# One bank at a time: twelve pieces of the expert weights' folds between the operations of the last batch

## The chip, the cores and the metric

The kernel runs on one core of a Trainium2 chip. The metric is the time of one execution on the device in microseconds (us); of several executions the median is taken. A core has a matrix engine (TensorE, PE in the rows), a vector engine (VectorE, DVE), a scalar engine (ScalarE, ACT), a general one (GpSimd, POOL) and a queue that issues transfers (SyncE, SP). Each engine works off its own list of instructions in order; they wait for each other by counting semaphores. TensorE writes its results to PSUM, eight banks of 128 x 512 float32; ScalarE and VectorE read them there.

## The reference

`x` and `ctx` are 32 batches of 128 rows by 128 columns. Two gated layers follow each other. The first has attention with 16 heads of width 64 from `x` to `ctx`, added to `x` with a gain, and a feed-forward part with a gate; the second has attention with 16 heads of width 8, and a mixture of 8 experts of which each row uses two. Each expert's three weights have a low-rank (LoRA) part of rank 16:

```python
def _lora_in(xf, W, b, A, B):
    base = jnp.einsum('td,ehd->teh', xf, W)
    low = jnp.einsum('ter,ehr->teh', jnp.einsum('td,erd->ter', xf, A), B)
    return base + low + b
```

A layer norm (mean and variance of each row) comes ahead of every part. All arithmetic of the reference is float32.

## The kernel before, in words

The kernel is one program of five stages, each a block with a barrier at its end: preparation, first attention, first feed-forward, second attention, experts. A float32 factor is held as two float16 parts: a high half (a copy on ScalarE) and a low half (what the copy lost, a subtraction on VectorE from the same PSUM bank); a product is three float16 products, high by high, high by low and low by high (`product`, lines 112 to 116).

The first attention runs over the 32 batches, with `step(b, par)` for each engine as a written order: `project_t`, `project_v`, `rough` and `turn_peak` prepare batch b+1 while `scores`, `times_v`, `turn_o` and `output` finish batch b (lines 871 to 968 for TensorE). For each of four groups of heads `scores` fills bank 4 or 5, ScalarE makes two exponentials (`exps`), GpSimd the low half of the probabilities (line 613), `times_v` multiplies with V into bank 6, VectorE divides (`norm`, lines 754 to 763), `turn_o` transposes the result into bank 7, ScalarE copies its high half (`hi_o`), VectorE subtracts for the low half (`lo_o`). `output` multiplies the eight blocks with the output weights into bank 7; VectorE adds the residual (line 774) and takes the row statistics (line 779); GpSimd makes mean and scale of them (`layer_norm`). The feed-forward stage begins with `normalize` on VectorE (line 1159), which waits for GpSimd's norm of the last batch, and a transpose on TensorE (line 1223).

The last batch (b = 31) prepares no next one, and banks 0 to 3 are then free. There the kernel folds the experts' weights: `fold_experts(which)` (line 936) for the first up-projection, the second, and the down-projection. It transposes 16 blocks of 128 x 128 (line 955) into banks 0 to 3, four to each, and adds a LoRA product of 16 rows to each block (line 959); a float32 product is two passes in the records, so there are 32. The LoRA operands of bank q lie on rows 32q to 32q + 15, so they use the q-th of four strips of 32 rows of the array. In the LoRA loop q runs fastest: neighbouring products go to four strips and four banks. ScalarE then copies the four banks to float16 (`hi_experts`, line 664) and VectorE subtracts (`lo_experts`, line 785), in blocks of four as well; the next fold waits for all four (`e_hi`, `e_lo`). `expert_targets(n)` (line 207) says which bank goes where; n counts 0 to 11, four to a fold.

Of the kernel before, what the change touches and what calls it, by code (L numbers as in the profile page):

```python
# [40 lines left out]
R = 16  # L41
# [4 lines left out]
def gated_layers(nc, x, ctx, mask, g_xattn, g_ffn, wq0, wk0, wv0, wo0, w_r, w_k, w_v, mu_r, mu_k,  # L46
# [3 lines left out]
    with ExitStack() as whole:  # L50
# [478 lines left out]
        with ExitStack() as att:  # L529
# [95 lines left out]
            @block.scalar  # L625
            def _(act):
                def hi_turned(a, par, kept=0):
                    act.wait_ge(turn_done, a + 1)
                    ahead(act, ctx_kept[par], kept)
                    act.activation(xcT[:, par, 0, :], TURN[:, 0:2 * P], ACT.Copy).then_inc(turn_hi, 1)  # L630

                def hi_peak(a, par):
                    act.wait_ge(peak_turned, a + 1)
                    act.activation(peakT[0:H, par, :], TURN[0:H, 0:P], ACT.Copy).then_inc(peakT_hi, 1)

                def hi_t(a, par, g):
                    act.wait_ge(proj_done, 6 * a + g + 1)
                    act.activation(t_s[:, par, 0, HG * g:HG * g + HG, :].rearrange("p h q -> p (h q)"),  # L638
                                   bank[1 + g % 2][:, :], ACT.Copy).then_inc(proj_hi, 1)

                def hi_v(a, par, j):
                    act.wait_ge(proj_done, 6 * a + G + j + 1)
                    act.activation(v_s[:, par, 0, 8 * j:8 * j + 8, 0:D0],
                                   bank[1 + j][:, :].rearrange("p (h d) -> p h d", d=D0), ACT.Copy).then_inc(proj_hi, 1)

                def exps(b, g):
                    n = G * b + g
                    act.wait_ge(score_done, n + 1)
                    ahead(act, problo_done, n - 1)
                    ahead(act, pv_done, n - 1)  # L650
                    act.activation(prob[:, g % 2, :], bank[4 + g % 2][:, :], ACT.Exp, scale=float(D0) ** -0.5)  # L651
                    act.activation(prob_hi[:, g % 2, :], bank[4 + g % 2][:, :], ACT.Exp, scale=float(D0) ** -0.5)\  # L652
                       .then_inc(exp_done, 1)

                def hi_o(b, g):
                    act.wait_ge(oturn_done, G * b + g + 1)
                    act.activation(oT[:, 0, 2 * g:2 * g + 2, :].rearrange("p c q -> p (c q)"),
                                   OUTB[:, 0:2 * P], ACT.Copy).then_inc(oturn_hi, 1)

                def hi_experts(which):  # L660
                    for n in range(4 * which, 4 * which + 4):
                        act.wait_ge(e_filled, n + 1)
                        to, src = expert_targets(n)
                        act.activation(to[0], src, ACT.Copy).then_inc(e_hi, 1)

                def step(b, par, kept=0, first=False, after=2):

                    a, ap = b + 1, 1 - par
                    if after >= 1:
                        hi_t(a, ap, 0)  # L670
                    exps(b, 0)
                    if not first:
                        hi_o(b - 1, 2)
                    if after >= 1:
                        hi_t(a, ap, 1)
                    if not first:
                        hi_o(b - 1, 3)
                    exps(b, 1)
                    if after >= 1:
                        hi_t(a, ap, 2)  # L680
                    exps(b, 2)
                    hi_o(b, 0)
                    if after == 0:
                        hi_experts(0)
                    if after >= 1:
                        hi_t(a, ap, 3)
                    exps(b, 3)
                    if after == 0:
                        hi_experts(1)
                    if after >= 2:  # L690
                        hi_turned(b + 2, par, kept)
                    if after >= 1:
                        hi_v(a, ap, 0)
                    hi_o(b, 1)
                    if after >= 1:
                        hi_peak(a, ap)
                        hi_v(a, ap, 1)

                hi_turned(0, 0)
                for g in range(G):  # L700
                    hi_t(0, 0, g)
                act.wait_ge(blanks_ready, 3)
                hi_v(0, 0, 0)
                hi_v(0, 0, 1)
                hi_turned(1, 1)
                hi_peak(0, 0)
                step(0, 0, 16, first=True)
                with act.Fori(0, QUADS) as i:
                    for j in range(1, 5):
                        step(4 * i + j, j % 2, 32 * i + 16 * (j // 2) + 16)  # L710
                step(B - 3, 1, 16 * (B // 2 - 1))
                step(B - 2, 0, after=1)
                step(B - 1, 1, after=0)
                hi_experts(2)
                hi_o(B - 1, 2)
                hi_o(B - 1, 3)

            @block.vector
            def _(dve):
# [45 lines left out]
                def lo_o(b, g):  # L765
                    dve.wait_ge(oturn_hi, G * b + g + 1)
                    cs = slice(2 * g, 2 * g + 2)
                    dve.tensor_tensor(oT[:, 1, cs, :].rearrange("p c q -> p (c q)"), OUTB[:, 0:2 * P],
                                      oT[:, 0, cs, :].rearrange("p c q -> p (c q)"), ALU.subtract).then_inc(oturn_lo, 1)
# [8 lines left out]
                    dve.wait_ge(res_done, b + 1)  # L778
                    dve.bn_stats(stat[:, bass.ds(b, 1), :], xs[:, bass.ds(b, 1), :]).then_inc(stat_done, 1)

                def lo_experts(which):
                    for n in range(4 * which, 4 * which + 4):
                        dve.wait_ge(e_hi, n + 1)
                        to, src = expert_targets(n)
                        dve.tensor_tensor(to[1], src, to[0], ALU.subtract).then_inc(e_lo, 1)

                def step(b, par, first=False, after=2):
                    a, ap = b + 1, 1 - par
# [22 lines left out]
                    if after >= 1:  # L811
                        maxima(a, 2)
                    lo_o(b, 0)
                    if after == 0:
                        lo_experts(0)
                    if after >= 1:
                        lo_t(a, ap, 3)
                        maxima(a, 3)
# [3 lines left out]
                        lo_v(a, ap, 0)  # L822
                    lo_o(b, 1)
                    norm(b, 2)
                    if after == 0:
                        lo_experts(1)
                    if after >= 1:
                        lo_peak(a, ap)
                        lo_v(a, ap, 1)
# [17 lines left out]
                        step(4 * i + j, j % 2)  # L847
                step(B - 3, 1)
                step(B - 2, 0, after=1)
                step(B - 1, 1, after=0)  # L850
                norm(B - 1, 3)
                lo_experts(2)
                lo_o(B - 1, 2)
                lo_o(B - 1, 3)
                residual(B - 1)
                statistics(B - 1)

            @block.tensor
            def _(pe):
# [73 lines left out]
                    pe.transpose(OUTB[:, 0:P], o[:, 0:P], ident[:, :])  # L933
                    pe.transpose(OUTB[:, P:2 * P], o[:, P:2 * P], ident[:, :]).then_inc(oturn_done, 1)

                def fold_experts(which):

                    pe.wait_ge(up_loaded[which], 16)
                    ahead(pe, e_hi, 4 * which)
                    ahead(pe, e_lo, 4 * which)  # L940

                    def of(q, i):
                        to = bank[q][:, i * P:(i + 1) * P]
                        rows = slice(32 * q, 32 * q + R)
                        if which == 2:
                            e, c = 4 * (i // C) + q, i % C
                            return (to, w2_s[:, e, c * P:(c + 1) * P], a2_s[rows, i // C, c * P:(c + 1) * P],
# [1 line left out]
                        w, a, bT = ((w1_s, a1_s, bb1_T), (w3_s, a3_s, bb3_T))[which]  # L949
                        return to, w[:, 4 * i + q, :], a[rows, i, :], bT[rows, i, :]  # L950

                    for q in range(4):
                        for i in range(4):
                            to, w, _, _ = of(q, i)
                            pe.matmul(to, w, ident[:, :], start=(i == 0), stop=False, is_transpose=True)
                    for i in range(4):
                        for q in range(4):
                            to, _, a, bT = of(q, i)
                            last = pe.matmul(to, a, bT, start=False, stop=(i == 3))
                            if i == 3:  # L960
                                last.then_inc(e_filled, 1)

                def output(b):
                    pe.wait_ge(oturn_lo, G * b + G)
# [5 lines left out]
                def step(b, par, ctx_count=0, first=False, after=2):  # L970
# [10 lines left out]
                    scores(b, par, 1)  # L981
                    if not first:
                        turn_o(b - 1, 3)
                    if after == 0:

                        pe.wait_ge(lora_loaded, LORA)
                        pe.wait_ge(proj_lo, 6 * B)
                        pe.wait_ge(peakT_lo, B)
                        fold_experts(0)
                    if after >= 1:  # L990
                        project_t(a, ap, 2)
                        rough(a, ap, 1)
# [3 lines left out]
                    scores(b, par, 2)  # L996
                    turn_o(b, 0)
                    times_v(b, par, 1)
                    if after == 0:
                        fold_experts(1)  # L1000
                    if after >= 1:
                        project_t(a, ap, 3)
                        rough(a, ap, 2)
# [5 lines left out]
                        project_v(a, ap, 0)  # L1009
                    turn_o(b, 1)  # L1010
                    times_v(b, par, 2)
                    if after == 0:
                        fold_experts(2)
                    if after >= 1:
                        project_v(a, ap, 1)
                        turn_peak(a, b + 3 if after >= 2 else B)
# [14 lines left out]
                        step(4 * i + j, j % 2, 32 * i + 16 * (j // 2) + 32)  # L1031
                step(B - 3, 1, 16 * (B // 2))
                step(B - 2, 0, after=1)
                step(B - 1, 1, after=0)
                turn_o(B - 1, 2)
                times_v(B - 1, 1, 3)
                turn_o(B - 1, 3)
                output(B - 1)


# [1080 lines left out]
```

## Time and profile before

| | us |
|---|---|
| median of the runs | 1083.59 (1081.6 to 1084.03) |
| the profiled execution | 1080.78 |
| its span, first to last instruction | 1079.0 |
| TensorE busy / VectorE / ScalarE / GpSimd | 966.6 / 813.8 / 659.5 / 568.7 |
| mean granted TensorE clock over the span | 0.942 of full speed |

The profiled execution is one run of the program; times inside it are counted from its first instruction. A row of a timeline gives the start and the length of an instruction, or of several of one kind that follow each other (xN), and in brackets how long the engine had been idle before it and what ended that. Lengths of neighbouring instructions on one engine overlap by a little. The granted clock has two levels here, 1.00 (2.4 GHz) and 0.50 (1.2 GHz).

### The profile page before, as it was taken

What the parts mean: (1) busy time and instruction counts of PE and PEld (TensorE: products, weight loads), DVE (VectorE), ACT (ScalarE), POOL (GpSimd) and SP (SyncE); (2) the same over time, 40 slices, a digit from 0 to 9 for tenths busy, and PEclk for the clock granted to TensorE, in tenths of its full rate; (3) what the DMA queues carried; (4) which work ended last, traced back from release to release, by engine and by line L of the source; (5) the groups of instructions that cost most, each with busy time, mean ns of one, the idle gap of its engine ahead of it and who ended that gap; (6) DMA issues with size and microseconds to landing.
All of it is one profiled execution on the core that took longest, in us unless ns stands there. A gap on an engine that the chain in (4) does not pass through costs nothing. (4 is left out here: it accounts for less than half of the span.)

```text
span 1079.0 us, 34558 instructions
## 1 busy us (share of the span) xinstructions
PE 966.6 (90%) x12081; PEld 677.0 (63%) x12081; DVE 813.8 (75%) x2015; ACT 659.5 (61%) x1320; POOL 568.7 (53%) x879
## 2 busy tenths in 40 slices
PE   3599999999999999957649999999759999999997
PEld 3477787777878877745515555555436666666665
DVE  6588888888888888734637888887547777778775
ACT  3377676777777767523417777776636666566664
POOL 5245545555555555411626677787825555555554
PEclk8699999999999999957959999999969999999999
DMA  8400000000000000002000000000000000000000
GB/s 202 131 12 13 10 10 10 10 12 12 10 10 10 10 10 8 5 1 80 0 16 16 17 17 15 15 17 16 3 1 2 12 11 11 10 0 10 10 10 11
DMA packets 39921, 21.03 MB, mean 19 GB/s; under 512 B 20470, under 2 KB 36396, under 8 KB 39852
## 3 DMA queue, kind: packets, MB, share of 16 engines
q1 hardware_dynamic: 37660, 18.59, 6.7%
q10 hardware_dynamic: 2192, 1.51, 0.5%
q8 instruction: 45, 0.74, 0.3%
q14 instruction: 24, 0.20, 0.1%
HBM read 12.74 MB, written 2.10 MB: 14 GB/s over the span
## 5 line engine op out<-in xcount | busy, mean ns | idle before, releaser
L613 POOL TENSOR_TENSOR prob_lo<-prob,prob_hi 128x512 f16<-128x512 f32 x128 | 148.1, 1157 | 195.6 <-ACT prob_hi L652 195.6
L1837 POOL TENSOR_TENSOR g_s<-g,g_s 128x512 f16<-128x512 f32 x128 | 145.4, 1157 | 140.6 <-ACT g_s L1870 140.6
L1383 POOL TENSOR_TENSOR pr_lo<-pr,pr_hi 128x512 f16<-128x512 f32 x128 | 144.0, 1157 | 71.4 <-ACT pr_hi L1450 71.4
L651 ACT ACTIVATE prob<-bank 128x512 f32<-128x512 f32 x128 | 76.3, 596 | 91.4 <-PE bank L910 89.9
L1969 DVE SCALAR_TENSOR_TENSOR g<-bank,cols,silu 128x512 f32<-128x512 f32 x128 | 94.0, 748 | 41.6 <-ACT silu L1863 22.7
L1863 ACT ACTIVATE silu<-bank,cols 128x512 f32<-128x512 f32 x128 | 86.7, 684 | 59.0 <-PE bank L116 58.1
L1449 ACT ACTIVATE pr<-bank 128x512 f32<-128x512 f32 x128 | 80.6, 630 | 37.3 <-PE bank L1671 36.0
L114 PE MATMUL bank<-xcT,qk 128*128 128x128 f16 x512 | 95.0, 223 | 8.7 <-DVE v_s L746 7.6
L1870 ACT ACTIVATE g_s<-g 128x512 f16<-128x512 f32 x128 | 79.8, 628 | 33.0 <-DVE g L1969 21.2
L114 PE MATMUL bank<-zT,up 128*128 128x512 f16 x256 | 97.7, 381 | 0.0
L116 PE MATMUL bank<-zT,up 128*128 128x512 f16 x256 | 97.5, 381 | 0.0
L115 PE MATMUL bank<-zT,up 128*128 128x512 f16 x256 | 97.5, 381 | 0.0
L751 DVE TENSOR_REDUCE peak<-bank 128x4 f32<-128x512 f32 x128 | 87.5, 684 | 11.4 <-PE bank L890 11.4
L115 PE MATMUL bank<-xcT,qk 128*128 128x128 f16 x512 | 94.5, 222 | 0.0
L116 PE MATMUL bank<-xcT,qk 128*128 128x128 f16 x512 | 94.4, 222 | 0.0
L114 PE MATMUL bank<-down,g_s 128*128 128x128 f16 x512 | 89.2, 219 | 4.5 <-POOL g_s L1837 4.5
L1979 DVE SCALAR_TENSOR_TENSOR acc<-bank,gate,acc 128x128 f32<-128x128 f32 x256 | 72.0, 344 | 27.2 <-PE bank L116 26.5
L739 DVE TENSOR_TENSOR t_s<-bank,t_s 128x512 f16<-128x512 f32 x128 | 87.1, 680 | 4.3 <-ACT t_s L638 4.3
L115 PE MATMUL bank<-down,g_s 128*128 128x128 f16 x512 | 89.1, 219 | 0.0
L116 PE MATMUL bank<-down,g_s 128*128 128x128 f16 x512 | 89.1, 219 | 0.0
L638 ACT ACTIVATE t_s<-bank 128x512 f16<-128x512 f32 x128 | 77.7, 607 | 15.6 <-PE bank L116 15.6
L1526 DVE TENSOR_REDUCE peak_rows<-bank 128x4 bf16<-128x512 f32 x128 | 82.6, 688 | 4.0 <-PE bank L1645 4.0
(295 smaller groups left out, 3339.4 us busy)
## 6 DMA issues: line engine op xcount, KB each, us to landing
xs<-x SPq DMA_DIRECT2D x4, 512.0 KB, 10.9
ctx_in<-ctx SPq DMA_DIRECT2D x32, 64.0 KB, 1.8
ctxT<-xcT SPq DMA_DIRECT2D x32, 64.0 KB, 2.0
q_slots<-q_all SPq DMA_DIRECT2D x32, 64.0 KB, 1.9
x_out<-acc SPq DMA_DIRECT2D x8, 256.0 KB, 2.3
w_s<-L_ffn_W SPq DMA_DIRECT2D x1, 1024.0 KB, 10.3
k_groups<-k_all SPq DMA_DIRECT2D x32, 32.0 KB, 1.9
wv_s<-L_xattn_w_v ACTq DMA_DIRECT2D x1, 512.0 KB, 5.4
```

The lines of the kernel that those rows point to most:

```text
L114: pe.matmul(to, left[0], right[0], start=start, stop=False)
L115: pe.matmul(to, left[0], right[1], start=False, stop=False)
L116: return pe.matmul(to, left[1], right[0], start=False, stop=stop)
L613: pool.tensor_tensor(prob_lo[:, par, :], prob[:, par, :], prob_hi[:, par, :], ALU.subtract).then_inc(problo_done, 1)
L739: dve.tensor_tensor(t_s[:, par, 1, hs, :].rearrange("p h q -> p (h q)"), bank[1 + g % 2][:, :], t_s[:, par, 0, hs, :].rearrange("p h q -> ...
L751: dve.tensor_reduce(peak[:, HG * g:HG * g + HG], ROUGH[:, :].rearrange("p (h k) -> p h k", k=P), AX.X, ALU.max).then_inc(peak_done, 1)
L1383: pool.tensor_tensor(pr_lo[:, g, :], pr[:, g, :], pr_hi[:, g, :], ALU.subtract).then_inc(c_lo, 1)
L1449: act.activation(pr[:, g, :], SCORE1[g][:, :], ACT.Exp, scale=float(D1) ** -0.5)
L1526: dve.tensor_reduce(peak_rows[:, :, i], ROUGH1[i % 2][:, :].rearrange("p (g k) -> p g k", k=P), AX.X, ALU.max).then_inc(c_max, 1)
L1837: pool.tensor_tensor(g_s[:, e % 2, c, 1, :], g32[:, c, :], g_s[:, e % 2, c, 0, :], ALU.subtract).then_inc(g_lo, 1)
L1863: act.activation(silu[:, c, :], H1B[c][:, :], ACT.Silu, bias=b1_col[:, C * e + c:C * e + c + 1]).then_inc(silu_done, 1)
L1969: dve.scalar_tensor_tensor(out=g32[:, c, :], in0=H3B[c][:, :], scalar=b3_col[:, C * e + c:C * e + c + 1], in1=silu[:, c, :], op0=ALU.add, ...
```

## The change

The three folds become twelve pieces of one bank each (`expert_piece(n)`), and `step(31)` is written out for TensorE, ScalarE and VectorE with the pieces, their copies and their subtractions one by one between the other operations. A piece makes its four transposes and then its four LoRA products, all into one bank. It waits until the copy and the subtraction of the piece four before it are done. Its first lines and TensorE's new order:

```diff
-                def fold_experts(which):
+                def expert_piece(n):
...
+                    which, q = divmod(n, 4)
+                    if q == 0:
+                        pe.wait_ge(up_loaded[which], 16)
+                    ahead(pe, e_hi, n - 3)
+                    ahead(pe, e_lo, n - 3)
+                    rows = slice(32 * q, 32 * q + R)
...
-                    for q in range(4):
-                        for i in range(4):
-                            to, w, _, _ = of(q, i)
-                            pe.matmul(to, w, ident[:, :], start=(i == 0), stop=False, is_transpose=True)
                     for i in range(4):
-                        for q in range(4):
-                            to, _, a, bT = of(q, i)
-                            last = pe.matmul(to, a, bT, start=False, stop=(i == 3))
-                            if i == 3:
-                                last.then_inc(e_filled, 1)
+                        to, w, _, _ = of(i)
+                        pe.matmul(to, w, ident[:, :], start=(i == 0), stop=False, is_transpose=True)
+                    for i in range(4):
+                        to, _, a, bT = of(i)
+                        last = pe.matmul(to, a, bT, start=False, stop=(i == 3))
+                    last.then_inc(e_filled, 1)
...
-                step(B - 1, 1, after=0)
+                scores(B - 1, 1, 0)
+                pe.wait_ge(lora_loaded, LORA)
+                pe.wait_ge(proj_lo, 6 * B)
+                expert_piece(0)
+                expert_piece(1)
+                turn_o(B - 2, 2)
+                times_v(B - 2, 0, 3)
+                expert_piece(2)
+                scores(B - 1, 1, 1)
+                expert_piece(3)
+                turn_o(B - 2, 3)
+                expert_piece(4)
+                expert_piece(5)
+                times_v(B - 1, 1, 0)
+                output(B - 2)
+                expert_piece(6)
+                scores(B - 1, 1, 2)
+                expert_piece(7)
+                turn_o(B - 1, 0)
+                times_v(B - 1, 1, 1)
+                expert_piece(8)
+                scores(B - 1, 1, 3)
+                expert_piece(9)
+                turn_o(B - 1, 1)
+                times_v(B - 1, 1, 2)
+                expert_piece(10)
                 turn_o(B - 1, 2)
                 times_v(B - 1, 1, 3)
                 turn_o(B - 1, 3)
+                expert_piece(11)
                 output(B - 1)
```

ScalarE's and VectorE's orders for the last batch (`hi_expert(n)` is one copy, `lo_expert(n)` one subtraction; they stand in for the calls in blocks of four):

```diff
+                exps(B - 1, 0)
+                hi_expert(0)
+                hi_o(B - 2, 2)
+                hi_expert(1)
+                hi_o(B - 2, 3)
+                exps(B - 1, 1)
+                hi_expert(2)
+                hi_expert(3)
+                exps(B - 1, 2)
+                hi_expert(4)
+                hi_o(B - 1, 0)
+                hi_expert(5)
+                exps(B - 1, 3)
+                hi_expert(6)
+                hi_o(B - 1, 1)
+                hi_expert(7)
                 hi_o(B - 1, 2)
+                hi_expert(8)
+                hi_expert(9)
                 hi_o(B - 1, 3)
+                hi_expert(10)
+                hi_expert(11)
...
+                norm(B - 2, 3)
+                lo_expert(0)
+                lo_o(B - 2, 2)
+                lo_expert(1)
+                lo_o(B - 2, 3)
+                lo_expert(2)
+                norm(B - 1, 0)
+                lo_expert(3)
+                residual(B - 2)
+                statistics(B - 2)
+                norm(B - 1, 1)
+                lo_expert(4)
+                lo_o(B - 1, 0)
+                lo_expert(5)
+                lo_o(B - 1, 1)
+                lo_expert(6)
+                norm(B - 1, 2)
                 norm(B - 1, 3)
-                lo_experts(2)
+                lo_expert(7)
                 lo_o(B - 1, 2)
+                lo_expert(8)
                 lo_o(B - 1, 3)
                 residual(B - 1)
                 statistics(B - 1)
+                for n in range(9, 12):
+                    lo_expert(n)
```

## Rows read from the trace of the kernel before

**Rows 1.** Waits, 449 to 490 us: us in total, times, the longest.

```profile
PE bank L955 <- DVE up L785: 9.8, 2, 5.8
```

**Rows 2.** Stretches with busy time of each engine and the granted clock.

```profile
core 0: us, PE busy (x) PEld busy (x) DVE busy (x) ACT busy (x) POOL busy (x), PEclk, DMA share, GB/s
...
449.00:458.00 9.00, 8.30 (x132) 6.98 (x130) 3.32 (x10) 3.45 (x8) 3.25 (x6) 1.00 0.01 2
458.00:463.10 5.10, 1.31 (x12) 1.34 (x13) 3.39 (x7) 2.60 (x6) 1.15 (x1) 1.00 0.01 3
463.20:490.00 26.80, 16.21 (x146) 13.21 (x144) 7.34 (x16) 6.05 (x13) 3.12 (x11) 0.50 0.00 1
490.00:500.70 10.70, 4.50 (x32) 4.05 (x33) 3.16 (x11) 1.19 (x2) 2.18 (x11) 0.50 0.55 145
```

**Rows 3.** Timeline of TensorE, 451 to 498 us: start, length, instruction, idle before.

```profile
451.52 1.93 PE L955 MATMUL bank<-ident,w_s 128*128 128x128 f32 x16
453.38 1.17 PE L959 MATMUL bank<-bb_T,a_s 16*128 16x128 f32 x32
454.49 0.20 PE L114 MATMUL bank<-v_s,prob_hi 128*128 128x65 f16 x1
...
454.87 0.22 PE L114 MATMUL bank<-o,oT 128*128 128x128 f16 x1
...
456.21 0.38 PE L114 MATMUL bank<-t_s,xcT 128*128 128x512 f16 x1
...
457.08 0.28 PE L933 MATMUL bank<-ident,o_s 128*128 128x128 f32 x1
...
457.30 0.19 PE L114 MATMUL bank<-v_s,prob_hi 128*128 128x65 f16 x1
...
461.79 2.34 PE L955 MATMUL bank<-ident,w_s 128*128 128x128 f32 x16 [3.96 <-DVE up L785]
464.06 2.09 PE L959 MATMUL bank<-bb_T,a_s 16*128 16x128 f32 x32
...
474.87 3.65 PE L955 MATMUL bank<-ident,w_s 128*128 128x128 f32 x16 [5.82 <-DVE up L785]
478.45 2.09 PE L959 MATMUL bank<-bb_T,a_s 16*128 16x128 f32 x32
...
485.37 0.44 PE L933 MATMUL bank<-ident,o_s 128*128 128x128 f32 x1 [3.55 <-DVE oT L768]
...
486.97 0.29 PE L114 MATMUL bank<-o,oT 128*128 128x128 f16 x1 [0.94 <-DVE oT L768]
...
497.31 0.29 PE L114 MATMUL bank<-mix,xT 128*128 128x128 f16 x1 [1.47 <-DVE xT L1167]
```

**Rows 4.** Timeline of VectorE, 489 to 494 us.

```profile
489.74 0.29 DVE L774 TENSOR_TENSOR xs<-bank,xs 128x128 f32<-128x128 f32 x1 [2.83 <-PE bank L116]
...
493.55 1.12 DVE L1159 TENSOR_SCALAR f_xn<-xs,mean,rstd 128x128 f32<-128x128 f32 x4 [3.19 <-POOL xT L1093]
```

**Rows 5.** Groups of TensorE by line, 0 to 70 us: busy us, mean ns.

```profile
L500 PE MATMUL bank<-kT,qT 64*128 64x128 f32 x32 | 4.7, 420 | 0.7 <-ACT kT L365 0.7
```

**Rows 6.** Instructions of line 959, all folds: ns shortest/median/longest.

```profile
L959 PE MATMUL bank<-bb_T,a_s x96: 270/416/578, 453.4 to 480.1; 16*128 16x128 f32 x96
```

**Rows 7.** Timeline of ScalarE and VectorE, 448 to 460 us.

```profile
448.85 0.69 DVE L746 TENSOR_TENSOR v_s<-bank,v_s 128x512 f16<-128x512 f32 x1
...
451.72 0.38 ACT L657 ACTIVATE oT<-bank 128x256 f16<-128x256 f32 x1 [1.05 <-PE bank L934]
452.14 0.42 DVE L768 TENSOR_TENSOR oT<-bank,oT 128x256 f16<-128x256 f32 x1 [1.01 <-ACT oT L657]
...
457.87 0.18 DVE L758 RECIPROCAL inv<-bank 128x4 f32<-128x4 f32 x1 [0.84 <-PE bank L116]
458.09 0.42 DVE L761 TENSOR_TENSOR o_s<-bank,inv 128x256 f32<-128x256 f32 x1
...
459.16 2.48 DVE L785 TENSOR_TENSOR up<-bank,up 128x512 f16<-128x512 f32 x4
```

More of the change, by code:

```diff
@@ L658, in hi_o, with hi_expert @@
                                    OUTB[:, 0:2 * P], ACT.Copy).then_inc(oturn_hi, 1)
[L660 to L664, printed above, removed]
+                def hi_expert(n):
+                    act.wait_ge(e_filled, n + 1)
+                    to, src = expert_targets(n)
+                    act.activation(to[0], src, ACT.Copy).then_inc(e_hi, 1)
                 def step(b, par, kept=0, first=False, after=2):
@@ L682, in step @@
                     hi_o(b, 0)
-                    if after == 0:
-                        hi_experts(0)
                     if after >= 1:
@@ L687, in step @@
                     exps(b, 3)
-                    if after == 0:
-                        hi_experts(1)
                     if after >= 2:
@@ L712, in _ @@
                 step(B - 2, 0, after=1)
-                step(B - 1, 1, after=0)
-                hi_experts(2)
+                exps(B - 1, 0)
[14 more added lines that the diff above has]
+                hi_expert(7)
                 hi_o(B - 1, 2)
+                hi_expert(8)
+                hi_expert(9)
                 hi_o(B - 1, 3)
+                hi_expert(10)
+                hi_expert(11)
             @block.vector
@@ L779, in statistics, with lo_expert @@
                     dve.bn_stats(stat[:, bass.ds(b, 1), :], xs[:, bass.ds(b, 1), :]).then_inc(stat_done, 1)
[L781 to L785, printed above, removed]
+                def lo_expert(n):
+                    dve.wait_ge(e_hi, n + 1)
+                    to, src = expert_targets(n)
+                    dve.tensor_tensor(to[1], src, to[0], ALU.subtract).then_inc(e_lo, 1)
                 def step(b, par, first=False, after=2):
@@ L813, in step @@
                     lo_o(b, 0)
-                    if after == 0:
-                        lo_experts(0)
                     if after >= 1:
@@ L824, in step @@
                     norm(b, 2)
-                    if after == 0:
-                        lo_experts(1)
                     if after >= 1:
@@ L849, in _ @@
                 step(B - 2, 0, after=1)
-                step(B - 1, 1, after=0)
+                norm(B - 2, 3)
[15 more added lines that the diff above has]
+                norm(B - 1, 2)
                 norm(B - 1, 3)
-                lo_experts(2)
+                lo_expert(7)
                 lo_o(B - 1, 2)
+                lo_expert(8)
                 lo_o(B - 1, 3)
@@ L934, in turn_o, with of @@
                     pe.transpose(OUTB[:, P:2 * P], o[:, P:2 * P], ident[:, :]).then_inc(oturn_done, 1)
-                def fold_experts(which):
[L938 to L942, printed above, removed]
+                def expert_piece(n):
[5 more added lines that the diff above has]
+                    rows = slice(32 * q, 32 * q + R)
+                    def of(i):
                         to = bank[q][:, i * P:(i + 1) * P]
-                        rows = slice(32 * q, 32 * q + R)
                         if which == 2:
@@ L983, in step @@
                         turn_o(b - 1, 3)
[L984 to L989, printed above, removed]
                     if after >= 1:
@@ L998, in step @@
                     times_v(b, par, 1)
-                    if after == 0:
-                        fold_experts(1)
                     if after >= 1:
@@ L1011, in step @@
                     times_v(b, par, 2)
-                    if after == 0:
-                        fold_experts(2)
                     if after >= 1:
@@ L1033, in _ @@
                 step(B - 2, 0, after=1)
-                step(B - 1, 1, after=0)
+                scores(B - 1, 1, 0)
[24 more added lines that the diff above has]
+                expert_piece(10)
                 turn_o(B - 1, 2)
```

## The prediction, made before the change was run

> **What bounds the kernel now.** I read the list of waits for the end of the first attention first: TensorE stands still twice before a fold's first transpose, 9.8 us in sum, and what it waits for is VectorE's low-half subtraction [rows 1]. Then the table of stretches, for the clock: TensorE runs at 1.00 of its clock (2.4 GHz) up to 463.1 us and at 0.50 (1.2 GHz) from there to 500.7 us, and between 458 and 463.1 us it is busy for 1.31 us only [rows 2]. Last, the timeline of TensorE there: each fold is one block of 16 transposes and 32 LoRA passes, and the next waits 3.96 and 5.82 us for the four banks to be emptied; two shorter waits, 3.55 and 0.94 us, follow the third [rows 3]. TensorE's order is one queue, so the chain from 449 to 490 us is: a block on TensorE, four copies on ScalarE and four subtractions on VectorE with TensorE idle, the next block at half clock. After the last output come the residual, the norm on GpSimd and the feed-forward's first normalise, in series [rows 4]. What moves the residual's start (489.74 us) moves the rest of the kernel by as much.
>
> **The change part by part.** It removes no arithmetic: 48 transposes, 96 LoRA passes, 12 copies and 12 subtractions stay, no DMA moves. It removes the block waits, puts the folds earlier (the first ahead of the turn of the batch before), and turns the LoRA loop round: before, neighbouring passes go to four 32-row strips of the array and four banks, after, eight in a row go to one strip and one bank.
>
> *Price of a piece at full clock.* Transposes: 1.93 us for 16 is 0.12 each [rows 3], 0.48 for four. LoRA: 32 passes took 1.17 us, 37 ns each [rows 3]. Does a piece get a quarter of that, 0.29 us, or does its strip take as long alone as four beside each other, 1.17 us? The nearest row is the fold of the score weights at the kernel's start: also float32, each pass on one half of the array's rows, so at most two beside each other: 4.7 us for 32 passes, 147 ns each [rows 5]. One of them lasts 420 ns in the mean, as the LoRA passes do, two thirds of which ran at half clock (median 416 ns, [rows 6]), so I set it against these at half clock: 2.09 us, 65 ns each [rows 3]. Half the parallelism costs 2.25 times per pass, so a quarter costs 4 to 4.5 times 37 ns, 146 to 165 ns. I take 4 times: eight passes are 1.17 us, a piece is 1.65 us, twelve are 19.8 us, against 3 x (1.93 + 1.17) = 9.3 us in blocks. The ends: 12 x (0.48 + 0.29) = 9.2 us and 12 x (0.48 + 1.32) = 21.6 us.
>
> The Trainium skill, TensorEngine Tiling (Array Packing), section "Tiling Modes", says that different tiles can load weights and multiply in parallel. By that rule the old order had four tiles at work and a piece has one, and the eight passes cost the whole 1.17 us; the trace's ratio of 2.25 agrees, and the mean of 37 ns per pass, carried over, would be the 9.2 us.
>
> *TensorE's work, full clock.* The first piece can start when the last value projection's low half is written, at 448.85 + 0.69 = 449.54 us [rows 7], say 449.6. From there: pieces 19.8; three scores at 457.08 - 456.21 = 0.87, 2.6; six turns at 457.30 - 457.08 = 0.22, 1.3; five products with V at 454.87 - 454.49 = 0.38, 1.9; two outputs at 456.21 - 454.87 = 1.34, 2.7 [rows 3]. Sum 28.3 us.
>
> *Waits that are left or new.* A piece needs its bank emptied, four pieces back. For pieces 4 to 7 and 9, with a subtraction every 2.48/4 = 0.62 us [rows 7] and the queues as written, I find it done 1.7 us or more before TensorE comes; the copies and subtractions there hide beside later pieces. Three places don't hide.
> - Piece 8 needs subtraction 4, queued on VectorE behind the normalisation of the product that TensorE has issued just before. Product's end 0.2, normalisation 457.87 to 458.51 = 0.64, subtraction 0.62, release 461.79 - 461.64 = 0.15 [rows 3, 7]: 1.6 us. Behind the waiting piece stand the last scores, and ScalarE's exponentials for them.
> - Piece 10 needs subtraction 6, behind the low half of the second turn: copy 0.38 and subtraction 0.42 [rows 7], then 0.62, and 0.3 of releases, less the product of 0.38 that TensorE does meanwhile: 1.35 us.
> - The last turn needs a low half that is queued behind normalisation and subtraction 7: 0.2 + 0.64 + 0.62 + 0.42 + 0.1 = 2.0 us.
> Sum 4.95 us. Subtraction 2 ahead of the first normalisation and 6 ahead of the third make these late by about 1 us at most; TensorE is in a piece of 1.65 us then. The last three subtractions come behind the statistics: 1.9 us beside GpSimd's norm, in which VectorE stood idle for 3.19 us [rows 4]; without that cover they would cost the 1.9. Piece 11 lies between the last turn and the output and covers the 0.94 us of copy and subtraction there [rows 3].
>
> *Sum.* 449.6 + 28.3 + 4.95 = 482.85, and 0.15 to the residual: 483.0 against 489.74 us, 6.7 us earlier, if the clock stays up to the end. Near the end TensorE has a wait of 2 us and a piece in which little is streamed; if the clock falls there, the piece's LoRA (2.09 - 1.17 = 0.9) and the output (1.34) cost 2.2 us more. I take half, 1.1. The feed-forward starts at half clock today until 500.7 us, 3.4 us after its first projections began [rows 2, 3]; where the chip raises it again may shift by some 2 us either way, taken as nothing. So 5.6 us.
>
> Profiled execution: 1080.78 us (span 1079.0) becomes 1075.2. The median of the runs before is 1083.59, 2.8 above; the same 5.6 off that gives **1078.0 us**.
>
> **The rivals.**
> 1. *The clock falls inside the folds* (slower). The mechanism: in the stretch from 458 to 463.1 the clock was still 1.00, TensorE's only work at its end was 1.4 us of transposes, and it was 0.50 behind it [rows 2, 3]; and the third fold, 3.65 us of transposes and 2.09 of LoRA passes without a gap between them, did not bring it back [rows 2, 3]. If one-strip passes on 16 rows and transposes are too little work, the clock falls during pieces 3 to 5, which follow each other with only a turn between. For it: those rows. Against: TensorE had truly been idle for 3.96 us before the fall, and from 449 to 458 the clock held with a whole fold in it [rows 2]. Price: every piece left costs 3.65/4 + 2.09 = 3.0 us, 1.35 more [rows 3]; scores, products, outputs and turns double. After piece 5 there remain six pieces (8.1 more), two scores, four products, two outputs and four turns (6.8 more): 14.9 us against a gain of 6.7, 8 us slower, 1092; from piece 2 on, by the same count, 15 slower, 1099. It decides if the fall comes before piece 9; from there on some 6 us are lost, and the time is the same to 1 us.
>  The Trainium skill, TensorE: Matmul & The Clock Gate, "Part 4: PE-mode transpose", says that transposes do not count as work for the clock the same way; by that this rival gains, and the fall after the lone transposes at 461.79 us agrees, though an idle stretch stood before them.
> 2. *Strips overlap anyway*: a piece is 0.77 us. TensorE's work is then 17.7 us and the waits grow to some 6 us: residual near 473.5, 16 us faster, 1067. For it only the mean of 37 ns; against it [rows 5].
> 3. *The waits only change places*: every piece that follows an attention step pays its bank, as 8 and 10 do. Two more waits of 1.6 us, and the clock down from the end of piece 10 on (piece 11, a product, two turns and the output, 3.5 us by the prices of rival 1), leave nothing: 1083.5. For it: today's waits ahead of folds are all of this kind [rows 1]; against it, the 1.7 us by which the queues as written are ahead.
>
> **How the numbers follow.** Forecast, clock up at least to piece 9: 0.53, own range 1074 to 1081.3 (without and with a fall at the end, and 2 us for the restart and the run). Rival 1: 0.33, 1086 to 1099. Rival 2: 0.05. Rival 3 and a fall near piece 9: 0.09. This kernel's runs tell a change from none at about 0.2%, 2.2 us. Faster: 0.53 + 0.05, less the 0.02 of the first case that lands within 2.2 us: 0.56. Same: 0.09 and 0.02, 0.11. Slower: 0.33. The range runs from 1073.5 to 1092: it leaves out rival 2 and the dearest third of rival 1, and holds the middle of both signs.
>
> **What the changed profile would show.** Right: the granted clock 1.00 from 450 to about 480 us, LoRA groups of eight passes in 1.1 to 1.2 us, TensorE's waits for VectorE's subtraction at pieces 8 and 10 only, the residual near 483 us, the last three subtractions inside GpSimd's norm. Wrong: a clock of 0.50 ahead of piece 9; pieces of 0.8 us; a wait ahead of pieces 4 to 7; or a gap between GpSimd's norm and the first normalise that the subtractions fill.

## The result and the profile after

The change made the kernel slower: median 1090.03 us (1086.72 to 1093.9, 6 runs) against 1081.44 (1080.44 to 1084.03, 6 runs), ratio 1.0075, 95% interval 1.005 to 1.01. The forecast was 1078.0, counted from the 1083.59 us of the first three runs; the first rival, the clock falling inside the folds, is what happened. The profiled execution took 1086.72 us, span 1084.9: it is the fastest of the six, so the trace accounts for 5.9 of the 8.6 us.

The stretches of the profile after, cut where the clock changes (columns as in [rows 2]):

```profile
450.50:454.10 3.60, 3.56 (x26) 3.01 (x27) 0.00 (x0) 1.39 (x3) 1.73 (x3) 1.00 0.02 5
454.20:460.90 6.70, 6.70 (x38) 4.98 (x37) 2.13 (x5) 0.87 (x2) 0.00 (x0) 0.50 0.00 0
461.00:464.30 3.30, 3.30 (x27) 2.72 (x25) 0.59 (x2) 2.04 (x5) 0.61 (x1) 1.00 0.00 0
464.50:471.20 6.70, 6.70 (x52) 6.14 (x52) 2.12 (x6) 0.10 (x1) 0.35 (x1) 0.50 0.00 0
471.30:478.00 6.70, 5.27 (x50) 4.24 (x49) 2.14 (x5) 2.45 (x5) 1.16 (x1) 1.00 0.01 2
478.10:481.40 3.30, 3.30 (x15) 1.93 (x14) 0.00 (x0) 1.17 (x3) 0.00 (x1) 0.50 0.00 0
481.50:484.80 3.30, 2.05 (x26) 1.75 (x24) 1.54 (x4) 1.18 (x3) 2.49 (x10) 1.00 0.00 0
484.90:508.70 23.80, 15.53 (x97) 12.93 (x97) 8.39 (x22) 4.62 (x9) 2.66 (x12) 0.50 0.32 86
```

The first fall comes behind pieces 0 and 1, after 3.60 us in which TensorE was busy for 3.56: hardly any idle time lies in that stretch. The clock comes back three times and falls again each time. TensorE's timeline after, with the answers to [rows 3]:

```profile
450.54 0.63 PE L986 MATMUL bank<-ident,w_s 128*128 128x128 f32 x4 [0.37 <-issue]
451.10 1.15 PE L989 MATMUL bank<-bb_T,a_s 16*128 16x128 f32 x8
452.18 0.66 PE L986 MATMUL bank<-ident,w_s 128*128 128x128 f32 x4
...
454.76 1.10 PE L986 MATMUL bank<-ident,w_s 128*128 128x128 f32 x4
455.79 2.07 PE L989 MATMUL bank<-bb_T,a_s 16*128 16x128 f32 x8
457.79 0.61 PE L114 MATMUL bank<-t_s,xcT 128*128 128x512 f16 x1
...
476.57 0.63 PE L986 MATMUL bank<-ident,w_s 128*128 128x128 f32 x4 [1.43 <-DVE up L798]
...
484.34 0.63 PE L986 MATMUL bank<-ident,w_s 128*128 128x128 f32 x4 [1.25 <-DVE up L798]
...
490.00 0.45 PE L962 MATMUL bank<-ident,o_s 128*128 128x128 f32 x1 [1.76 <-DVE oT L782]
```

Eight passes on one strip last 1.15 us, where 32 on four strips lasted 1.17 [rows 3]; a piece takes 452.18 - 450.54 = 1.64 us at full clock and 457.79 - 454.76 = 3.03 at half. VectorE at the end, with the answers to [rows 4]:

```profile
496.23 0.29 DVE L788 TENSOR_TENSOR xs<-bank,xs 128x128 f32<-128x128 f32 x1 [4.68 <-PE bank L116]
...
496.76 1.87 DVE L798 TENSOR_TENSOR down<-bank,down 128x512 f16<-128x512 f32 x3
500.05 1.12 DVE L1206 TENSOR_SCALAR f_xn<-xs,mean,rstd 128x128 f32<-128x128 f32 x4 [1.42 <-POOL xT L1140]
```

Executions start the last batch up to 2.2 us apart, so I measure from the four matmuls that end scores(31, 0) (448.88 us before, 449.77 after) to the residual of batch 31: 489.74 - 448.88 = 40.9 us before, 46.5 after. The span grew by 5.9 us, that stretch by 5.6.

### The profile page after: what moved, and what is told of

Its sections match the earlier page's. It is cut to its first block and busy times, and to the rows that moved or that the text cites. A ratio compares the mean times of both kernels' runs of the same rounds, so it can differ in the third digit from the quotient of the medians.

```text
span 1084.9 us, 34563 instructions
## 1 busy us (share of the span) xinstructions
PE 980.1 (90%) x12081; PEld 687.5 (63%) x12081; DVE 813.0 (75%) x2015; ACT 660.4 (61%) x1320; POOL 569.6 (53%) x879
```

## Experiments

All eight hold the same dense work and, but for e3, the same number of passes in that stretch. One row of each, from behind those four matmuls to the residual; the column to watch is PEclk, third from the end.

Before:

```profile
449.10:489.70 40.60, 25.80 (x289) 21.53 (x285) 13.69 (x31) 12.09 (x26) 7.42 (x17) 0.67 0.00 1
```

After:

```profile
450.20:496.20 46.00, 41.21 (x285) 33.74 (x285) 11.52 (x28) 12.62 (x26) 7.34 (x16) 0.69 0.00 1
```

e1, the order of the passes alone:

```profile
449.90:501.00 51.10, 36.27 (x285) 31.54 (x283) 13.47 (x31) 12.52 (x26) 7.31 (x16) 0.64 0.00 1
```

e2, passes on all rows:

```profile
451.20:481.20 30.00, 25.23 (x285) 23.64 (x285) 11.48 (x28) 12.57 (x26) 7.32 (x16) 1.00 0.01 2
```

e3, no LoRA passes:

```profile
449.00:471.90 22.90, 16.97 (x189) 14.52 (x189) 11.37 (x29) 12.30 (x26) 7.34 (x16) 0.87 0.01 1
```

e4, blocks at the new places:

```profile
450.90:475.30 24.40, 20.04 (x286) 16.74 (x285) 11.21 (x28) 12.11 (x26) 7.33 (x16) 0.95 0.01 2
```

e5, e4 with one strip after the other:

```profile
449.60:480.50 30.90, 27.05 (x285) 23.04 (x285) 11.15 (x28) 12.47 (x26) 7.35 (x16) 0.84 0.01 2
```

e6, pairs of banks:

```profile
449.60:480.50 30.90, 25.55 (x286) 21.74 (x285) 11.47 (x28) 12.51 (x26) 7.35 (x16) 0.84 0.01 2
```

e7, passes on 32 rows:

```profile
449.70:491.30 41.60, 37.06 (x286) 30.41 (x285) 11.54 (x28) 12.62 (x26) 7.31 (x16) 0.75 0.01 1
```

e8, passes on 64 rows:

```profile
449.40:491.60 42.20, 37.66 (x285) 30.86 (x285) 11.52 (x29) 12.62 (x26) 7.31 (x16) 0.74 0.01 1
```

| | median us | ratio to before, 95% | stretch us |
|---|---|---|---|
| before | 1081 | 1 | 40.9 |
| after | 1090.03 | 1.0075, 1.005 to 1.01 | 46.5 |
| e1 order alone | 1089.95 | 1.0082, 1.005 to 1.0115 | 51.5 |
| e2 all rows | 1070.07 | 0.9888, 0.9868 to 0.9909 | 30.5 |
| e3 no LoRA | 1063.07 | 0.9826, 0.9807 to 0.9844 | 23.3 |
| e4 blocks, new places | 1064.92 | 0.9846, 0.9825 to 0.9867 | 24.8 |
| e5 as e4, one strip after the other | 1070.89 | 0.99, 0.9882 to 0.9918 | 31.4 |
| e6 pairs of banks | 1070.27 | 0.9908, 0.9888 to 0.9928 | 31.3 |
| e7 32 rows | 1081.26 | 1.002, 0.9998 to 1.0043 | 42.0 |
| e8 64 rows | 1080.71 | 0.9994, 0.9984 to 1.0004 | 42.6 |

**e1, the order of the passes alone.**

```diff
-                    for i in range(4):
-                        for q in range(4):
+                    for q in range(4):
+                        for i in range(4):
                             to, _, a, bT = of(q, i)
```

> The kernel before, its three blocks at their old places; only the LoRA loop is turned round, so that eight passes in a row go to one 32-row strip. Theory S (a strip alone takes as long as four beside each other): the 32 passes of a block take 4 x 1.15 = 4.6 us at full clock in place of 1.17, and 4 x 2.07 = 8.3 us at half clock in place of 2.09; with the first block at full clock and two at half clock 3.4 + 2 x 6.2 = 15.8 us more, with all at full clock 10.3 more: 1091 to 1097 against 1081.4 for the kernel before. Rival P (the order of the passes costs nothing, and the places of the pieces and their waits made the change slower): within 2 us of the kernel before.

Measured 1089.95 us: that loop alone, at the old places, costs as much as the whole change. Its LoRA blocks in TensorE's timeline:

```profile
453.97 2.82 PE L959 MATMUL bank<-bb_T,a_s 16*128 16x128 f32 x32
...
469.25 5.13 PE L959 MATMUL bank<-bb_T,a_s 16*128 16x128 f32 x32
```

2.82 us at full clock and 5.13 at half against 1.17 and 2.09 [rows 3], not the 4.6 and 8.3 expected, and so the time lies just under theory S's range: with strips directly behind each other a block costs 2.4 times, not four times. Only in a piece, between transposes on all rows, do eight passes cost the whole 1.15. Rival P falls. The clock moved too:

```profile
449.90:457.30 7.40, 6.86 (x87) 6.03 (x86) 1.69 (x5) 2.72 (x6) 3.04 (x4) 1.00 0.01 2
457.40:460.70 3.30, 3.30 (x25) 2.52 (x23) 1.09 (x4) 0.00 (x0) 0.00 (x0) 0.50 0.00 0
```

It fell at 457.3 us, right behind the first block and ahead of any long wait, where in the kernel before it held to 463.1 [rows 2]. Instructions and operands are the same in both, so here the order alone brought it down. Of the 10.6 us by which the stretch grew, 1.65 + 2 x 3.04 = 7.7 are the LoRA passes themselves; the rest goes with the earlier fall. In every run here the next strip is the next bank as well, so none tells the two apart.

**e2, all rows.** The LoRA product of a piece becomes a product of the same count and type on 128 rows; the folded weights are others.

```diff
-                        to, _, a, bT = of(i)
-                        last = pe.matmul(to, a, bT, start=False, stop=(i == 3))
+                        to, w, _, _ = of(i)
+                        last = pe.matmul(to, w, ident[:, :], start=False, stop=(i == 3))
```

> The changed kernel with its twelve pieces at the same places, but each LoRA product replaced by a float32 product over all 128 rows of the array (the folded weights are then others): as many passes, each as long. Theory R (passes on 16 rows of one strip are too little work for the clock, and that is why it falls): granted clock 1.00 from 449 us to the end of the pieces, pieces of 1.65 us, residual of the last batch some 33 us after the first piece begins, as predicted with the clock up: 1075 to 1078. Rival Q (the passes' rows do not matter to the clock; the transposes, float32 or the waits bring it down): the clock rises and falls as in the changed kernel, residual 45 us after the first piece, 1087 to 1092.

Measured 1070.07 us, better than either theory said. TensorE's timeline, and the row of the stretch from the first piece to the feed-forward:

```profile
451.53 0.63 PE L986 MATMUL bank<-ident,w_s 128*128 128x128 f32 x4 [0.37 <-issue]
451.99 1.06 PE L989 MATMUL bank<-ident,w_s 128*128 128x128 f32 x8
452.88 0.60 PE L986 MATMUL bank<-ident,w_s 128*128 128x128 f32 x4
...
468.67 0.63 PE L986 MATMUL bank<-ident,w_s 128*128 128x128 f32 x4 [1.42 <-DVE up L798]
...
478.11 0.30 PE L962 MATMUL bank<-ident,o_s 128*128 128x128 f32 x1 [1.75 <-DVE oT L782]
```
```profile
451.50:486.10 34.60, 25.23 (x285) 23.64 (x285) 14.69 (x36) 12.27 (x26) 9.33 (x27) 1.00 0.01 1
```

Same places, same waits (1.42 and 1.75 us), as many passes, and the clock stays at 1.00. So neither the transposes nor the waits brought it down in the changed kernel; the passes on one strip did. Rival Q falls. That the few rows are what counts in them is not shown here: e2 also has other operands and no change between strip and full array. The rest of the surprise is the piece: 452.88 - 451.53 = 1.35 us, 0.3 less than with a strip. The Trainium skill, TensorEngine Tiling (Array Packing), section "Tiling Modes", says that a change of the tiling mode drains TensorE; the 0.3 us per piece, two changes each, agree with it, though no run here counts drains by themselves.

**e3, no LoRA.** The four LoRA products of each piece are left out.

```diff
                     for i in range(4):
                         to, w, _, _ = of(i)
-                        pe.matmul(to, w, ident[:, :], start=(i == 0), stop=False, is_transpose=True)
-                    for i in range(4):
-                        to, _, a, bT = of(i)
-                        last = pe.matmul(to, a, bT, start=False, stop=(i == 3))
+                        last = pe.matmul(to, w, ident[:, :], start=(i == 0), stop=(i == 3), is_transpose=True)
```

> The changed kernel without the LoRA products (48 of them left out, so the folded weights lack their low-rank part); transposes, copies, subtractions and all places stay. Theory S (the one-strip passes are the price): TensorE has 12 x 1.15 = 13.8 us less to do at full clock and up to 25 less at half clock, waits grow to some 6 to 8 us; residual 23 to 26 us after the first piece begins in place of 45.7: 1067 to 1071, and the clock 1.00 in more of the stretch than 0.8. Rival P (the places and the waits between the operations are the price): at or above the kernel before, 1081 or more.

Measured 1063.07 us, a stretch of 23.3: as theory S, but 4 us below its range in time. The LoRA passes are worth 23 us in the changed kernel, their own time and the clock together. In the kernel before they took 1.17 + 2 x 2.09 = 5.4 us, far less than the 18 us gained here, so the interleaved places as such are good: rival P falls again. The clock:

```profile
449.40:465.80 16.40, 12.67 (x159) 10.82 (x159) 8.55 (x22) 9.48 (x22) 6.60 (x14) 1.00 0.00 1
```

Pieces of transposes alone, among the same float16 products, kept it at 1.00 for 16.4 us; it fell behind a wait of 2.06 us.

**e4, blocks of four banks at the new places.** `fold_experts` as before, called behind scores(31, 0), output(30) and times_v(31, 2); copies and subtractions one by one.

```diff
-                expert_piece(0)
-                expert_piece(1)
+                fold_experts(0)
                 turn_o(B - 2, 2)
                 times_v(B - 2, 0, 3)
-                expert_piece(2)
                 scores(B - 1, 1, 1)
...
                 output(B - 2)
-                expert_piece(6)
+                fold_experts(1)
...
                 times_v(B - 1, 1, 2)
-                expert_piece(10)
+                fold_experts(2)
                 turn_o(B - 1, 2)
```

ScalarE's and VectorE's orders are written for the blocks: copies 0 to 3 between turns of batch 30 and ahead of exps(31, 1), 4 to 7 around exps(31, 2); subtractions 0 to 3 ahead of the first normalisation of batch 31, 9 to 11 behind its statistics.

> The changed kernel with the one-bank part undone: three blocks of four banks with the LoRA passes going round the four strips again, the first where piece 0 was, the second behind the output of batch 30, the third behind the third product with V; copies and subtractions one by one between the other operations, placed for the blocks. Theory S: a block 3.0 us at full clock, the evacuation of a block lies beside 2.9 to 3.4 us of other work on TensorE, waits of 0.5 to 3 us in all: residual 22 to 25 us after the first block begins, clock 1.00 nearly throughout: 1065 to 1070. Rival Q (folds between the operations bring the clock down whatever the strips): the clock at 0.50 for half of the stretch or more, residual 32 to 38 us after, 1075 to 1082.

Measured 1064.92 us, 1.5% faster than before and 2.3% faster than the change (0.9846 / 1.0075 = 0.977): the version to keep; it leaves nothing out. TensorE's timeline:

```profile
451.30 1.94 PE L984 MATMUL bank<-ident,w_s 128*128 128x128 f32 x16 [0.37 <-issue]
453.17 1.17 PE L988 MATMUL bank<-bb_T,a_s 16*128 16x128 f32 x32
...
459.02 1.92 PE L984 MATMUL bank<-ident,w_s 128*128 128x128 f32 x16
460.87 1.17 PE L988 MATMUL bank<-bb_T,a_s 16*128 16x128 f32 x32
...
466.38 1.94 PE L984 MATMUL bank<-ident,w_s 128*128 128x128 f32 x16 [0.38 <-DVE up L798]
468.25 1.17 PE L988 MATMUL bank<-bb_T,a_s 16*128 16x128 f32 x32
...
472.66 0.23 PE L114 MATMUL bank<-o,oT 128*128 128x128 f16 x1 [0.94 <-DVE oT L782]
```

The waits of 3.96 and 5.82 us [rows 3] became 0 and 0.38, because the evacuation of a block now has some 4 us of scores, products and an output beside it, and all three blocks run at full clock. Waits of 0.3 to 1.2 us ahead of turns and outputs are left.

**e5, e4 with the loop of e1.** The same two lines as in e1.

> The kernel of e4 with only the LoRA loop turned round again, so that a block's 32 passes go to one strip after the other, eight in a row. From the last scores(31, 0) matmuls to the residual of batch 31 e4 took 24.8 us. Theory S+R (a strip alone takes as long as four beside each other, and one-strip passes are too little work for the clock): the LoRA part of a block 3.8 to 4.6 us at full clock and 7.5 to 8.3 at half, the clock at 0.50 in part of the stretch: 24.8 + 3 x 3.4 = 35 us if the clock held, 40 to 46 with it down for half or more; kernel time 1078 to 1086. Theory S alone (strips cost time, the clock does not care): 35 us and 1075, clock 1.00 up to the last output. Rival P (the places alone made the change slower): as e4, 1065.

Measured 1070.89 us, stretch 31.4: nothing as expected but rival P's fall. The LoRA blocks take the 2.82 us of e1, so a held clock would give 24.8 + 3 x 1.65 = 29.8; the other 1.6 us are put down to the clock, 0.84 in the mean against e4's 0.95. With e1 this makes a table of two by two: the new places give 16.1 us with four strips at once and 20.1 with one after the other; the loop costs 10.6 us at the old places and 6.6 at the new.

**e6, pairs of banks.** Six pieces of two banks, the passes alternating between two strips, behind scores(31, 0), scores(31, 1), turn_o(30, 3), scores(31, 2), scores(31, 3) and turn_o(31, 3).

```diff
...
                     for i in range(4):
...
-                        to, _, a, bT = of(i)
-                        last = pe.matmul(to, a, bT, start=False, stop=(i == 3))
-                    last.then_inc(e_filled, 1)
+                        for q in range(first, first + 2):
+                            to, _, a, bT = of(q, i)
+                            last = pe.matmul(to, a, bT, start=False, stop=(i == 3))
...
```

> The changed kernel with six pieces of two banks in place of twelve of one; the LoRA passes alternate between two strips; ScalarE's and VectorE's orders are those of the changed kernel. Theory S: 16 passes of a piece take the 1.15 us of eight, a piece 0.9 + 1.15 = 2.1 us at full clock, six are 12.5 in place of 19.7. Theory R gives the clock twice the rows at work: if it holds, the stretch from the last scores(31, 0) matmuls to the residual is 12.5 + 8.5 + waits of 6 = 27 to 30 us, and the time 1066 to 1071; if it falls as in the changed kernel, 34 to 40 us, 1076 to 1083. Rival P: as the changed kernel, 1088 to 1091.

Measured 1070.27 us, inside the range for a held clock; the stretch of 31.3 lies just above its 27 to 30. Sixteen passes take what eight took:

```profile
450.98 1.16 PE L989 MATMUL bank<-bb_T,a_s 16*128 16x128 f32 x16
```

The clock held to 470.5 us, through a wait of 1.48 us, and fell right behind one of 1.71.

**e7 and e8, 32 and 64 rows.** As e2, on a part of the array (`w[part, :]` and `ident[part, :]`; the weights are others again).

> As e2 (each LoRA product replaced, other weights come out), but the product runs over the 32 rows of one strip, twice the 16 of the changed kernel and a quarter of e2's. Theory R (the rows at work decide the clock): between the changed kernel's 46.5 us and e2's 30.5 us from the last scores(31, 0) matmuls to the residual, nearer the changed kernel: 40 to 46 us, 1081 to 1090, the clock falling inside the pieces. Rival M (the strip mode decides, not the rows): as the changed kernel, 45 to 47 us, 1087 to 1091.

> As e7 with 64 rows, half the array, for the same passes of the same length. Theory R: the clock holds for most of the pieces, 31 to 37 us, 1070 to 1077. Rival M (a pass on a part of the array is too little for the clock whatever its rows): as the changed kernel, 45 to 47 us, 1087 to 1091.

Measured 1081.26 and 1080.71 us. A piece is 1.64 and 1.65 us, as in the changed kernel. Their stretches up to the fall and behind it, e7 and then e8:

```profile
450.00:470.80 20.80, 19.30 (x183) 16.03 (x184) 7.17 (x17) 7.09 (x15) 4.07 (x5) 1.00 0.01 2
470.90:491.30 20.40, 17.66 (x103) 14.28 (x101) 4.09 (x10) 5.28 (x11) 3.11 (x11) 0.50 0.00 1
```
```profile
449.70:469.70 20.00, 18.53 (x178) 15.43 (x179) 6.59 (x17) 7.05 (x15) 4.04 (x5) 1.00 0.01 2
469.90:491.60 21.70, 18.93 (x108) 15.23 (x105) 4.49 (x12) 5.28 (x11) 3.12 (x11) 0.50 0.00 1
```

With 16 rows the clock held for 3.6 us of pieces, with 32 and with 64 for 20, until just behind the wait of 1.42 us ahead of piece 8, and with 128 it held through that wait. e6, which keeps the LoRA operands and has two strips of 16 rows in turn, held for 20 us as well. So being on a part of the array does not decide by itself: rival M falls, and the rows at work at a time are the likely difference. But 64 rows were no better than 32, against theory R's 31 to 37 us, and the step from 64 to 128 also ends the change between strip and full array: how the clock weighs the rows stays open. Each figure is from the one execution that was traced; e7's times run from 1079.78 to 1089.3 us, so its clock need not fall alike each time.

## Why the prediction was wrong

The step that failed is the condition of the sum, "if the clock stays up to the end", taken as the likeliest case at 0.53; the clock fell at 454.1 us, behind piece 1, and what the sum left out came to some 12.4 us (below). The rest of the sum held, but for the 1.1 us set aside for a fall at the end, which e2, its clock up past the residual, did not need:
- *Price of a piece*: 1.65 us predicted, 1.64 measured; half clock 3.0 and 3.03; rival 2 falls. The way to it was partly luck. The passes of [rows 5] do not run on two halves of the rows at once: eight go to one half, then eight to the other (`fold`, line 500: the half goes with n), the order of e1, and their ratio of 2.25 belongs beside e1's 5.13 / 2.09 = 2.45, where neighbouring strips overlap in part. Two strips against four is e6: 1.16 us for 16 passes, twice the 37 ns each.
- *Waits*: 1.6, 1.35 and 2.0 us predicted at piece 8, piece 10 and the last turn; 1.43, 1.25 and 1.76 us of idle time measured, and none at pieces 4 to 7 and 9.
- *Cover*: the last three subtractions (1.87 us) lie inside GpSimd's norm, and VectorE still waits 1.42 us for it.
- *The sum with the clock up*: first piece to residual 483.0 - 449.6 = 33.4 us. e2, whose clock stays up, took 481.22 - 451.53 = 29.7; its pieces are 12 x 0.3 = 3.6 us cheaper, which makes 33.3.

So the changed kernel's 46.5 us are 30.5 (e2) + 3.6 for the dearer pieces + 12.4, the rest, for the clock. The gain of 6.7 us was there and the clock took it back nearly twice. Rival 1 had the mechanism and the direction; its price for a fall at piece 2, 15 us slower, was too high, because it let the clock stay down, and the trace shows it back at 461.0, 471.3 and 481.5 us. Its doubt about the transposes was not borne out: the clock held for 16.4 us of pieces without LoRA passes (e3).

I gave rival 1 0.33 on the ground that in [rows 2] the clock held from 449 to 458 us with a whole fold in it. That fold ran its LoRA passes on four strips at once, and dense products stood on either side; the same passes one strip at a time are other work to the clock (e1), and this was the very thing the change altered. Nor was the idle time of 3.96 us needed for a fall, which I had counted against the rival. The range, up to 1092, held the time only through the share of it that stood for rival 1.

The change lost in a second way that the forecast had priced but not drawn the conclusion from: 19.7 us of pieces against 8.9 of blocks at full clock, only to hide waits of some 14 us. e4 hides most of them without that price.

## What to carry to other kernels

Where small float32 products are packed into strips of the array, the order of the loop is the packing: cutting such a block by bank, with one strip to each, undoes it, so move the whole block and cut only its evacuation (e4 against the change, 1064.9 and 1090.0 us). Busy TensorE is not the same as TensorE at full clock: ask of each inserted piece how many rows it works on at a time, and if it is few, price the neighbours at half clock too. Test such a doubt by the same instructions on all rows, as e2, before trusting a sum made at full clock.

## What was not expected of the hardware

- The clock can fall and rise several times inside 35 us of nearly unbroken TensorE work (1.00 and 0.50 alternating, first fall after 3.60 us with 3.56 busy).
- The same LoRA passes on the same operands, at the same place: with four strips in turn the clock held to 463.1 us, with one strip after the other it fell at 457.3 (e1).
- As many passes at the same places, one traced execution each: first fall 3.6 us after the first piece began with 16 rows, 20 us with 32 and 64 (other operands), none in 34.6 us with 128.
- Blocks alike but for the order of the strips last 2.82 and 1.17 us, less than four times: a strip's passes overlap with the next strip's.
